# Two attention layers on one core: biases inside the weights, z transposed by DMA, every operation with its own step offset

### What is the reference?

```python
xn = _ln(x, ln_w, ln_b)                       # over the 256 features
q = xn @ Wq + bq
k = xn @ Wk + bk + (1.0 - src_mask) * -1000000.0
q = softmax(q.reshape(b, t, h, dh), axis=-1)  # over a head's features
k = softmax(k.reshape(b, t, h, dh), axis=1)   # over the tokens
v = ((xn @ Wv + bv) * src_mask).reshape(b, t, h, dh)
att = einsum('bnhd,bnhl->bhdl', k, v)
y = einsum('bnhd,bhdl->bnhl', q, att).reshape(b, t, d)
scale, shift = split(silu(emb) @ W_emb + b_emb)
hh = _ln(y, ln2_w, ln2_b) * (1.0 + scale) + shift
x = x + silu(hh) @ W_out + b_out
```

### What was edited?

**Biases in the weights.** z is kept as 256 (z + 1). The features of z sum to zero, so the features of z + 1 sum to 256, and a row added to every row of the weights comes out as a bias. The row is built once per layer by PE (`weight_rows`, fp32), DVE adds it in fp32 to the scaled weights, and ACT and DVE then split them into high and low. The two bias products per item and POOL's addend per item go; DVE adds the mask row alone.

**z.** DVE makes z (`x_normalise`, two operations of 256 columns), ACT the high part (`z_high`, adding 256), DVE the low part, all from SBUF to SBUF. SP then transposes both fp16 parts with one DMA each (128 x 512 values, 128 KB). PE no longer transposes z and `ps_k` serves `project_k` alone.

**Two banks at once.** `ps_qv` and `ps_y` become one tensor over two banks. The maximum of q, its subtraction, the reciprocals of y's sums and the division of y become one operation for both tiles; `q_maximum` now waits until both `v_masked` have read the banks.

**Own steps.** Every operation has its own offset: DVE's residual works ten items behind its x statistics, PE's `project_out` seven behind its `project_k`. There is no `finish`; the steps run on until they are empty. All later loads are issued by ACT in one go at the start, and SP stores all of layer 1 behind its last transpose.

```diff
-            def turn_z(a):
-                j, p = a.index, a.parity
-                pe.wait_ge(z_ready, j + 1)
...
+            def turned_z_free(a):
+                if not a.first_two:
+                    sp.wait_ge(k_done, a.index - 1)
+                    for t in range(T):
+                        sp.wait_ge(qv_done[t], a.index - 1)
...
+                sp.wait_ge(z_hi_ready, j + 1)
+                turned_z_free(a)
+                sp.dma_start_transpose(zt_hi[p][:, :].rearrange("p (m r) -> p m r", r=P), z_hi[p][:, :])\
+                  .then_inc(zt_hi_in[p], 16)
...
+                do(store, item(s, 50))
+                do(mask_row, item(s, 0))
+                do(turn_z_high, item(s, 0))
+                do(turn_z_low, item(s, 0))
...
+            load_sequences(2, 4, x_in[2])
+            load_chunked(wo_raw[0], w_out[0], C, w_late_in[0])
+            load_chunked(wemb[0], w_emb[0], EC, w_late_in[0])
+            load_chunked(w_raw[1], w_in[1], C, w_in_s[1])
+            load(row_b[1][:, :], rows[1].partition_broadcast(P), rows_in[1])
+            load_sequences(6, B - 6, x_in[3])
+            load_chunked(wo_raw[1], w_out[1], C, w_late_in[1])
+            load_chunked(wemb[1], w_emb[1], EC, w_late_in[1])
...
+                nc.scalar.activation(z_hi[p][:, :], z[p][:, :], ACT.Identity, bias=z_plus[:, 0:1]).then_inc(z_hi_ready, 1)
...
-                        if n == 0:
-
-                            mm(ps_qv[t][:, :], bias_sel[:, :], bias_hi_lo[l][:, :], start=False, stop=False)
...
+                do(attend, item(s, 3))
+                do(project_qv, item(s, 1), 0)
+                do(project_qv, item(s, 1), 1)
...
+                do(turn_exp_q, item(s, 2), item(s, 6))
+                do(project_out, item(s, 7), item(s, 2))
+                do(project_k, item(s, 0))
+                do(attention_out, item(s, 3))
+                do(turn_y, item(s, 5), item(s, 2))
+                do(turn_exp_k, item(s, 1), item(s, 7))
```

More of the change, by code:

```diff
@@ L139, in two_layers @@
         k_rsum = pair("k_rsum", [P, C])
[L140 removed]
+        att_e = [pair(f"att_e{l}_", [P, HEADS[l] * (DH[l] + 1)]) for l in range(L)]
         x_plus = pair("x_plus", [P, N])
@@ L195, in two_layers, with item, do, sequence_of @@
         block = ctx.enter_context(nc.Block())
[L197 to L211, removed]
+        def item(front, back):
+            return Item(front - back, B, L)
+        def do(operation, a, *rest):
+            if a.exists:
+                operation(a, *rest)
         def part(tile, i, width=D):
             return tile[:, i * width:(i + 1) * width]
+        def sequence_of(a):
+            return x_all[:, a.sequence * N:a.sequence * N + N]
         @block.sync
@@ L270, in _ @@
+            for s in range(LAST + 50):
+                step(s)
             sp.wait_ge(out_out, 16 * B)
@@ L389, in g_high @@
                     act.wait_ge(o_done, j - 1)
+                    act.wait_ge(g_lo_ready, j - 1)
                 nc.scalar.activation(g_hi[p][:, :], g[p][:, :], ACT.Copy, scale=G_SCALE).then_inc(g_hi_ready, 1)
-            def scale_exp_k(a):
-                j, p = a.index, a.parity
-                act.wait_ge(k_rsum_ready, j + 1)
-                for c in range(C):
-                    last = nc.scalar.activation(part(ek[p], c), part(ek[p], c), ACT.Copy, scale=k_rsum[p][:, c:c + 1])
-                last.then_inc(ek_scaled, 1)
@@ L400, in normalise @@
-            def normalise(a):
-                j, p = a.index, a.parity
-                act.wait_ge(x_shift_ready, j + 1)
-                if not a.first_two:
-                    act.wait_ge(zt_done, j - 1)
-                for t in range(T):
-                    last = nc.scalar.activation(part(z[p], t), x_all[:, a.sequence * N + t * D:a.sequence * N + t * D + D], ACT.Identity,
-                                                scale=x_rstd[p][:, t:t + 1], bias=x_shift[p][:, t:t + 1])
-                last.then_inc(z_ready, 1)
@@ L504, in _ @@
+            for s in range(LAST + 8):
+                step(s)
         @block.gpsimd
         def _(pool):
-            pool.wait_ge(neg_half_made, 1)
+            pool.wait_ge(consts_made, 1)
             def indicators_in_place():
@@ L1005, in _ @@
-            steps(dve, step, finish)
+                if s == 2:
+                    qv_bias_row(0)
+                if s == 10:
+                    out_weights_low(0)
+                if s == 20:
+                    out_weights_low(1)
+                if s == 5:
+                    film_columns(0)
+                do(g_low, item(s, 10))
+                do(y_divide, item(s, 7))
+                do(att_scale, item(s, 6))
+                do(x_aggregate, item(s, 1))
+                if s == 2:
+                    qv_weights(0)
@@ L1008, in _ @@
+                do(z_low, item(s, 1))
+                do(x_statistics, item(s, 0))
+                if s == 3:
+                    silu_cond()
+                if s == 2:
+                    qv_weights_low(0)
+                if s == 4:
+                    block_masks()
+                do(y_sums, item(s, 6))
+            for s in range(LAST + 10):
+                step(s)
         @block.tensor
@@ L1040, in film_products @@
-            def film_products(l, bank, first, parts):
-                if parts[0] == 0:
-                    pe.wait_ge(w_late_in[l], 32)
-                    pe.wait_ge(cond_silu, 1)
-                    pe.wait_ge(ck_made, l + 1)
-                for e in parts:
+                    mm(k_weight_row, part(fold[l], c, P), w_raw[l][:, c * W:c * W + D], start=(c == 0), stop=False)
+                for d in range(C):
+                    last = mm(part(k_weight_row, d, P), part(kb[l], d, P), ident[:, :], start=False, stop=(d == C - 1))
@@ L1285 @@
+            for s in range(LAST + 7):
+                step(s)
 def kernel(**inputs):
```

1017 lines of the change are left out of this document (434 added, 583 removed).

### Where does the old version spend its time?

The page is one execution under the profiler, slowest core; times in us unless marked ns, Lnnn a source line. Parts: engine busy times, 40 slices in busy tenths (PEclk is TensorE's granted clock), DMA queues, the critical chain, the costliest instruction groups (busy, mean ns, idle before and its releaser), DMA issues.

```text
span 344.4 us, 7428 instructions
## 1 busy us (share of the span) xinstructions
PE 318.7 (93%) x2328; PEld 249.6 (72%) x2328; DVE 275.5 (80%) x903; ACT 262.8 (76%) x587; POOL 184.6 (54%) x396
## 2 busy tenths in 40 slices
PE   2579999999999999999999999999999999997944
PEld 2238677777777887778777887778887777776622
DVE  4555899888888888996889888988888888867743
ACT  4244777888888888888868888899989888877741
POOL 1251565666655555666563755666566666533070
PEclk9969999999999999999999999999999999999978
DMA  7799100100000000000000011111111112100001
GB/s 221 209 377 342 36 19 0 26 10 15 16 18 15 17 16 17 17 17 17 8 10 15 3 43 45 42 29 30 48 49 46 49 47 47 48 32 30 30 4 61
DMA packets 16583, 18.26 MB, mean 53 GB/s; under 512 B 1760, under 2 KB 14752, under 8 KB 16544
## 3 DMA queue, kind: packets, MB, share of 16 engines
q1 hardware_dynamic: 15280, 17.12, 16.4%
q10 hardware_dynamic: 1264, 0.66, 0.8%
HBM read 13.55 MB, written 4.23 MB: 52 GB/s over the span
## 4 chain that ended last, share of the span: by engine, by line
PE 85%; DVE 5%; DMA 3%; POOL 2%; issue 2%; ACT 1%; SPq 0%; POOLq 0%; DVEq 0%
PE ps_qv L1096 24%; PE ps_eo L1209 12%; PE ps_zk L1079 11%; PE ps_att L1154 8%; PE ps_y L1173 8%; PE ps_qy L1189 4%; PE ps_qv L1100 4%; PE ps_eo L1129 4%; PE ps_zk L1064 4%; PE ps_qy L1113 4%; DMA m1r<-in_mask_row 1%; DMA m_row<-mask_rows 1%; PE ps_y L1050 1%; PE ps_att L1050 1%; POOL x_plus L579 1%
## 5 line engine op out<-in xcount | busy, mean ns | idle before, releaser
L524 POOL TENSOR_SCALAR y_ve<-y_mv 128x2 f32<-128x2 f32 x32 | 6.7, 208 | 89.6 <-DVE y_mv L871 89.5
L1096 PE MATMUL ps_qv<-w_hi,z_hi 128*128 128x512 f16 x128 | 49.3, 385 | 5.1 <-DVE bias_hi_lo L703 5.1
L1096 PE MATMUL ps_qv<-w_lo,z_hi 128*128 128x512 f16 x128 | 49.3, 385 | 0.0
L1096 PE MATMUL ps_qv<-w_hi,z_lo 128*128 128x512 f16 x128 | 49.1, 384 | 0.0
L552 POOL TENSOR_SCALAR k_add<-m_row,ck 128x256 f32<-128x256 f32 x64 | 42.7, 676 | 9.1 <-DMA m_row<-mask_rows 9.1
L764 DVE SCALAR_TENSOR_TENSOR z_lo<-ps_zk,z_hi 128x512 f16<-128x512 f32 x32 | 22.0, 689 | 26.7 <-ACT z_hi L317 26.7
L579 POOL TENSOR_TENSOR x_plus<-x_all,row_b 128x512 f32<-128x512 f32 x32 | 40.6, 1271 | 0.0
L408 ACT ACTIVATE z<-x_all,x_shift,x_rstd 128x256 f32<-128x256 f32 x64 | 34.6, 588 | 7.4 <-POOL x_shift L529 7.4
L1209 PE MATMUL ps_eo<-wo_hi,g_hi 128*128 128x256 f16 x128 | 35.5, 277 | 3.5 <-DVE x_all L892 1.7
L1173 PEld LDWEIGHTS ps_y<-att_e,eq_t 128*128 128x128 f32 x256 | 33.8, 190 | 6.1 <-issue 2.1
L1173 PE MATMUL ps_y<-att_e,eq_t 128*128 128x132 f32 (+1 forms) x256 | 34.7, 278 | 1.3 <-issue 1.3
(11 more groups left out here) (98 smaller groups left out, 869.4 us busy)
## 6 DMA issues: line engine op xcount, KB each, us to landing
m_row<-mask_rows SPq DMA_DIRECT2D x32, 128.0 KB, 3.2
out<-x_all SPq DMA_DIRECT2D x16, 256.0 KB, 2.2
x_all<-in_x SPq DMA_DIRECT2D x1, 2560.0 KB, 14.3
wemb<-in_w_emb SPq DMA_DIRECT2D x2, 1024.0 KB, 10.0
w_raw<-in_w_in SPq DMA_DIRECT2D x2, 768.0 KB, 6.5
x_all<-in_x SPq DMA_DIRECT2D x1, 1024.0 KB, 7.0
row_b<-in_rows SPq DMA_DIRECT2D x2, 384.0 KB, 7.1
x_all<-in_x ACTq DMA_DIRECT2D x2, 256.0 KB, 4.2
```

What stands on the lines that cost most here:

```text
L1096: last = mm(ps_qv[t][:, :], zz[p][:, c * S + t * P:c * S + (t + 1) * P], w[l][:, c * W + D:(c + 1) * W], start=(n == 0), stop=(n == 3 * C ...
```

### How fast was the old version?

| what | value |
|---|---|
| median of three runs | 347.56 us |
| the profiled execution | 346.21 us |
| its span, first to last instruction | 344.4 us |
| mean granted TensorE clock | 0.98 |
| busy: PE, DVE, ACT, POOL | 93%, 80%, 76%, 54% |
| start of the first, sixth and last k projection | 12.49, 66.82, 315.50 us |

### What did the forecast say?

PE was taken to bound the middle, the rest being front and tail. Front 64, middle 228.4 and tail 33 gave a span of 325.4 us, hence 328 predicted; range 311 to 350, the forecast case's own 318 to 338.

### What happened to the run time?

Faster: a run takes 5.6% less time than it did.

The changed kernel takes 327.39 us in the median of four runs (326.27 to 328.70), the kernel before 347.35 (344.38 to 347.93) on the same chip. The ratio is 0.944, its 95% interval 0.938 to 0.951. Predicted were 328. The profiled execution took 327.3 us, its span is 325.5.

What follows compares the result with a forecast made beforehand.

Steps and rivals of the forecast that it cites:

- PE in the middle: PE's work per item between sixth and last k projection: 9.26 − 0.87 = 8.40 us without bias products and z transpose.
- DVE: DVE's work per item in the middle: 8.18 to 8.44 us; with losses at waits, period taken as 8.5.
- DVE over 95% busy: Sign that the forecast is right: DVE busy over 95% of the middle.
- The transposes in the middle: The pair of DMA transposes per item has 9.8 us before anything waits; taken as 6.4 or less, hidden.
- The rival's price: Late transposes in the middle: each us over 9.8 adds half a us per period; 360 us at 12.5; chance 0.13.
- The sign against, a landing over 5 us: Sign that the forecast is wrong: a transpose landing time over 5 us.
- The front: Start to sixth k projection: ACT held by loads until 21 us, first k projection at 28, sixth at 64 against 66.82.
- The rival without a hold: At the front, ACT not held by its loads, free at about 9.5 us: front 12 us shorter, time 316; chance 0.13.
- The tail: Last k projection to the end: 33 us against 28.9, from 20.1 of PE work, 10.4 and 2 of waits.
- DVE as the bound: In the middle, slower two-input SBUF operations make DVE the bound: period about 9.0, time 341; chance 0.14.
- PE not shorter: A k projection reading z in two runs costs twice, 1.3 us more per item: time 362; chance 0.03.
- the fourth: Fourth chance listed: the DMA transposes are late and PE's k projection waits for them; chance 0.13.

Runs made afterwards that it cites:

- The two put-back runs: Changed kernel with, per item, two zero bias products added in one run and four PE transposes in the other: 340.06 and 339.67 us.
- dve_more: Changed kernel with one more addition of 512 fp32 columns per item on DVE: 339.06 us, ratio 0.976 to the kernel before.
- five_more_turns: Changed kernel with five more DMA transposes of the same size per item, issued by SP ahead of the pair: 395.01 us, ratio 1.137 to the kernel before.
- x_last: Changed kernel with ACT's 2560 KB load of x moved behind layer 1's output and conditioning weights: 321.38 us, ratio 0.924 to the kernel before.
- loads_later: Changed kernel with ACT issuing x of sequences 6 to 15 and layer 1's weights and rows after its steps 2, 4 and 6: 316.23 us, ratio 0.911.
- pool_more: Changed kernel with one more addition of 512 fp32 columns per item on POOL: 342.51 us, ratio 0.986 to the kernel before.
- film_spread: loads_later plus transposes ahead of mask rows, x in five loads, item 31's y operations earlier, layer 0's conditioning products in four groups: 320.17 us, ratio 0.922.

### Why was the prediction right, point by point?

*PE in the middle: right.* The period is 8.32 against 8.40 worked out, a little under the 8.4 to 8.6 that were to show it; the difference is attend, 0.89 for 0.97. The two put-back runs show both removed terms at 0.43.

*DVE: the operations right, the loss at the waits wrong.* z costs 0.64, inside 0.42 to 0.68; the merging is worth 0.28 (0.34 predicted). The prediction added 0.1 us for a DVE that is full to 97%. There is no such loss: PE sets the pace, and dve_more puts DVE at 7.93, under the whole 8.18 to 8.44 that was worked out. The 8.5 taken was 0.17 too high, about half of it this loss and half attend; 26 x 0.17 = 4.4 us, and the middle came out at 224.0 for 228.4. The sign "DVE over 95% busy" held in the window shown (152.72 of 158.88), though not throughout: in its last ten items (198.82 to 282.25) DVE is busy 78.13 of 83.43 us, 94%, and in the nine ahead of them 74.59 of 75.45.

*The transposes in the middle: right.* They land in 2.4 us, the pair in 3.75 of the 9.8, and PE does not wait for them. The queues there moved 3 to 49 GB/s before, not 8 to 49. The rival's price, half a microsecond of period per microsecond of delay, was not what came first: with five more of them SP's own issues set the period. That too many transposes can make the kernel slower than before is what five_more_turns shows, by that other path. The sign against, a landing over 5 us, appeared in the front only (7.7 us).

*The front: the hold right, its rule and the landing wrong, too short by 2.6.* ACT was held, and free at 22.0 for 21. But the 21 was worked out from all the bytes under way, and x_last shows that the load in front decides; besides, its own figures give 8.6 + (6.6 - 1.9)/0.36 = 21.7 where it wrote 20.5, and the list from there to the first k projection adds up to 27.4 where it wrote 28. That the number came so near is luck. With the hold alone gone the first k projection comes 6.3 us earlier (x_last), with the loads out of the way another 7.6 (loads_later); how these 7.6 divide between the remaining issues and the late landing is not separated. The rival without a hold had 316 with all loads in place; x_last, its nearest test, measures 321.38, and that loads_later measures 316.23 is chance. The step that failed most is the one behind the hold: the low k weights were done at 28.6, just as worked out (28), but the first `zt_lo` landed at 31.82. The prediction weighed the landing only in the middle and not in the front, where the load of the earlier trace rows with its 10.4 us stood beside it. The fill from the first to the sixth k projection took 34.65 for 36.

*The tail: 34.9 for 33*, with gates and `g_lo` of up to 1.57 us beside POOL's additions; how much of the 1.9 they are is not shown.

So the sum was right to 0.1 us of span (325.5 for 325.4) by luck, as the errors +2.6, -4.4 and +1.9 cancel. What the own step of every operation is worth no run shows by itself: it was not taken back alone, and the shorter fill and the longer tail both contain it.

*The rivals.* DVE as the bound: wrong for this kernel, though only 0.4 us per item away, and its mechanism is real (pool_more). In the changed kernel the gate takes 0.67 in the median for 0.80 before, with less work on POOL. PE not shorter: wrong, a k projection still takes 1.31. The chances given for a faster kernel add up to 0.82 without the fourth, not to 0.81 with a bit of it.

### What carries over to other kernels?

Issue loads that are needed late only when they are needed, or at least put the largest last: an engine that issues them stands behind the large one, and so does every operation after it. Price a new DMA separately in each stage of the kernel, by the rows that share its queues there. And whether a full engine is the bound is told by adding a known piece of work to it and to its neighbour, not by its busy share.

### What did the runs show of the hardware?

- The issue of the same load of 256 KB held its engine for 10.67 us right behind a load of 2560 KB, and for 0.53 us ahead of it.
- A transpose of 128 x 512 fp16 values from SBUF to SBUF took 1.19 us to issue in the median (2.39 at most) and 2.4 us to land, but the first `zt_lo` took 7.5 to 9.6 us to land while the first loads were under way. Seven of them and a mask row took SP 10.2 us to issue.
- TensorE's granted clock fell in loads_later from 1.00 (2.4 GHz) ahead of the 32 products of 16 columns to 0.74 in their stretch and to 0.50 (1.2 GHz) in the q, v projection right behind them; with wide products in between it stayed at 1.00 in the trace of film_spread. The three windows of loads_later, the clock third from the end:

```profile
24.00:26.00 2.00, 2.00 (x22) 1.95 (x19) 1.89 (x5) 0.52 (x1) 0.39 (x1) 1.00 0.64 143
26.00:29.50 3.50, 3.50 (x26) 3.44 (x26) 2.25 (x10) 2.29 (x7) 0.00 (x0) 0.74 1.03 286
29.50:32.00 2.50, 2.50 (x7) 0.90 (x6) 1.79 (x13) 0.00 (x0) 0.48 (x2) 0.50 1.18 316
```

- A DVE operation with two SBUF inputs that started 0.06 us behind a POOL addition of 512 fp32 columns ended 0.55 us after it: 1.52 us in the median for 0.69.
